# Recommender tower, one core: the first eight label chunks are loaded at other points of the schedule and into other buffers

### Which function is being tuned?

```python
E, U, C, T, N, B, K = (300, 300, 4, 8, 50, 512, 200)
P = E * (E - 1) // 2                                  # 44,850 pairs
q1 = _attn_pool(x, mask, w1, b1, w2)                  # x: (512, 50, 300), gathered
q2 = _attn_pool(x, mask, w3, b3, w4)
h = concatenate([q1, q2], axis=1) @ w5 + b5
f6 = h @ w6 + b6
g = (v @ v.T)[iu, ju]
cross = h[:, iu] * h[:, ju] * g
f7 = cross @ w7 + b7                                  # w7: (44850, 300)
out8 = concatenate([f6, f7], axis=1) @ w8 + b8
z = einsum('bu,bku->bk', out8, label_embedding)       # label_embedding: (512, 200, 300)
y = tower(concatenate([z, dense_ctx], axis=1))        # 216 -> 512 -> 256 -> 1
```

### What was edited?

Before, the eight chunks are issued one per visit, from the visit at tile 80 on (tiles 80, 82, up to 94), behind the whole attention. After it, a list gives each chunk a tile and the attention group whose sums must be done: by the kernel's own placement, chunks 0 to 3 at tiles 51, 57, 62 and 66, and chunks 4 to 7 at tiles 82, 86, 90 and 94. The order in which buffers are taken becomes `spare`, pieces 2, 3, 4, 5, 0, 1 of `stream`, `early`; a piece now begins at a row boundary of the attention's slots (302 elements each).

```diff
+SUMMED = {j: max(x for x, steps in TENSOR.items() if ("sum", j, NB - 1) in steps) for j in range(GROUPS - 3, GROUPS)}
+PREFETCH = [(SUMMED[GROUPS - 3] + 2, GROUPS - 3), (SUMMED[GROUPS - 3] + 8, GROUPS - 3),
+            (SUMMED[GROUPS - 2] + 2, GROUPS - 2), (SUMMED[GROUPS - 2] + 6, GROUPS - 2)]
+PREFETCH += [(H_AT[BT - 1] + 6 + 4 * n, GROUPS - 1) for n in range(SBUFS - len(PREFETCH))]
+
+HOMES = (7, 2, 3, 4, 5, 0, 1, 6)
...
             n = label_slot(c)[0]
-            size = LK * E
+            n, size = HOMES[n] if n < SBUFS else n, LK * E
             if n < 6:
-                return sflat[:, n * size:(n + 1) * size]
+
+                return sflat[:, n * LK * EW:n * LK * EW + size]
...
-                if earlier < later(H_AT[BT - 1], 16) <= now:
-
-                    sp.wait_ge(s_ws, NB * GROUPS)
-                    sp.wait_ge(s_hx, BT)
-                if now >= later(H_AT[BT - 1], 16) and sent < SBUFS:
+                while sent < SBUFS and PREFETCH[sent][0] <= now:
+
+                    sp.wait_ge(s_ws, NB * (PREFETCH[sent][1] + 1))
+                    if sent == SBUFS - 1:
+                        sp.wait_ge(s_hx, BT)
                     label_load(sent)
                     sent += 1
```

### What did one profiled run look like?

The page is one execution under the profiler, slowest core; times in us unless marked ns, Lnnn a source line. Parts: engine busy times, 40 slices in busy tenths (PEclk is TensorE's granted clock), DMA queues, the critical chain, the costliest instruction groups (busy, mean ns, idle before and its releaser), DMA issues.

```text
span 1097.9 us, 13339 instructions
## 1 busy us (share of the span) xinstructions
PE 930.3 (85%) x3698; PEld 685.3 (62%) x3698; DVE 711.9 (65%) x2644; ACT 593.7 (54%) x1629; POOL 320.4 (29%) x352
## 2 busy tenths in 40 slices
PE   1475989999999999969999999999999989895212
PEld 1254666777677777747777777777777667663212
DVE  4861997777885333219887843397878455679874
ACT  2633596867946414353444444553543568678543
POOL 7777747547520020020000000200002001334874
PEclk9688999999999999979999999999999999998555
DMA  8646988889644358986999995988999999998993
GB/s 267 215 113 165 344 299 292 279 301 333 205 148 136 132 155 274 401 289 253 380 375 382 378 383 190 283 338 335 350 350 359 385 412 408 409 394 343 425 427 160
DMA packets 91533, 331.32 MB, mean 302 GB/s; under 512 B 12258, under 2 KB 49324, under 8 KB 81220
## 3 DMA queue, kind: packets, MB, share of 16 engines
q1 hardware_dynamic: 78404, 296.86, 72.0%
q0 software_dynamic: 12288, 33.29, 10.3%
q10 hardware_dynamic: 768, 0.34, 0.1%
HBM read 329.45 MB, written 0.95 MB: 301 GB/s over the span
## 4 chain that ended last, share of the span: by engine, by line
PE 65%; DMA 16%; DVE 8%; POOL 5%; issue 3%; ACT 3%; SPq 0%; POOLq 0%; ACTq 0%; DVEq 0%
PE acc L1115 52%; PE xp L1073 8%; DMA raw<-in_w 8%; DMA stream<-in_lab 6%; POOL stream L632 4%; DVE room L700 3%; DVE stream L815 2%; DMA second<-h_rows 1%; PE xp L1094 1%; DVE cross L756 1%; ACT raw L901 1%; ACT xp L847 1%; PE xp L1174 1%; DVE cross L759 0%; PE acc L1130 0%
## 5 line engine op out<-in xcount | busy, mean ns | idle before, releaser
L1115 PE MATMUL acc<-raw,cross 128*128 128x300 f32 (+1 forms) x2840 | 746.9, 422 | 40.8 <-DVE cross L759 19.9
L1115 PEld LDWEIGHTS acc<-raw,cross 128*128 128x128 f32 (+1 forms) x2840 | 541.3, 192 | 232.1 <-DVE cross L759 27.3
L901 ACT ACTIVATE raw<-raw,g 128x300 f32<-128x300 f32 (+1 forms) x910 | 411.3, 532 | 271.3 <-DMA raw<-in_w 267.5
L756 DVE TENSOR_TENSOR cross<-first,second 128x640 f32<-128x640 f32 (+1 forms) x276 | 222.3, 825 | 199.4 <-PE acc L1115 110.5
L632 POOL DMA_INDIRECT stream<-in_pair,idx x200 | 202.2, 1011 | 106.2 <-issue 58.5
L815 DVE CUSTOM_DVE_ANT_0 stream<-stream,xp 128x300 f32<-128x300 f32 x497 | 196.1, 459 | 9.2 <-DMA stream<-in_lab 8.9
L652 POOL DMA_DIRECT2D room<-h_rows x40 | 27.6, 1032 | 512.6 <-DVE cross L768 429.8
L700 DVE SCALAR_TENSOR_TENSOR room<-stream,wsc 128x300 f32<-128x300 f32 x400 | 165.2, 468 | 16.2 <-DMA stream<-in_pair,idx 16.2
L1073 PE MATMUL xp<-stream,early 128*128 128x301 f32 x400 | 111.7, 430 | 10.6 <-DVE early L732 10.6
L847 ACT ACTIVATE xp<-stream 128x300 f32<-128x300 f32 x200 | 84.2, 421 | 43.1 <-DMA stream<-in_pair,idx 37.1
L1073 PEld LDWEIGHTS xp<-stream,early 128*128 128x128 f32 x400 | 78.0, 196 | 39.5 <-DVE early L732 13.0
(11 more groups left out here) (85 smaller groups left out, 316.4 us busy)
## 6 DMA issues: line engine op xcount, KB each, us to landing
raw<-in_w SPq DMA_DIRECT2D x190, 750.0 KB, 6.8
stream<-in_lab SPq DMA_DIRECT2D x56, 1500.0 KB, 10.1
early<-in_lab SPq DMA_DIRECT2D x9, 1500.0 KB, 13.1
spare<-in_lab SPq DMA_DIRECT2D x9, 1500.0 KB, 10.8
second<-h_rows SPq DMA_DIRECT2D x46, 256.0 KB
raw<-in_lab SPq DMA_DIRECT2D x4, 1500.0 KB, 25.5
second<-h_rows SPq DMA_DIRECT2D x46, 128.0 KB
stream<-in_pair,idx POOLq DMA_INDIRECT x200, 4.3
```

The lines of the kernel that those rows point to most:

```text
L756: ins = dve.tensor_tensor(cross[:, x % CR, 0:n, :], first[:, t, DG * s:DG * s + n, :], other.unsqueeze(1).broadcast_to([P, n, P]), ALU.mult)
L901: act.activation(tile, tile, ACT.Copy, scale=g[0:rows_of(u, k), DG * u + k:DG * u + k + 1])\
L1115: ins = pe.matmul(acc[:, t, 0:E], cross[0:rows, x % CR, k, :], raw[0:rows, v % RAWS, k * E:(k + 1) * E], start=False, stop=x == DONE[t] an ...
```

### How fast was the old version?

| what | value |
|---|---|
| time, median of 3 runs | 1099.52 us (1098.96 to 1099.8) |
| the profiled execution's own time | 1100.02 us |
| its span in the trace | 1097.9 us |
| TensorE (PE) busy | 930.3 us, 85% of the span |
| VectorE (DVE), ScalarE (ACT) busy | 711.9 us, 593.7 us |
| moved by DMA | 331.32 MB, mean 302 GB/s |
| `w7` blocks (`raw<-in_w`) | 190 issues of 750 KB, median 6.8 us to landing |
| chain that ended last | PE 65%, DMA 16%, DVE 8% |

### What happened to the run time?

New time over old: 0.9876, so faster.

The changed kernel takes 1086.15 us (median of four runs, 1083.37 to 1086.96), the kernel before 1099.24 us beside it (four runs). By the medians it is 13.1 us faster; the ratio of the two sets of runs is 0.9876 (that of the medians 0.9881), with a 95% interval of 0.9858 to 0.9893. The profiled execution took 1086.78 us, its span is 1084.6 us. TensorE's busy time falls from 930.3 to 921.0 us although it does the same matmuls.

What follows compares the result with a forecast made beforehand. TensorE was taken as the limit until about 460 us, then waiting for transfers in a full queue. 15.6 - 1.5 = 14 us gain; 1099.5 - 14 = 1085.5 us, plus 0.5 us for collisions: 1086 us, range 1081 to 1095.

Steps and rivals of the forecast that it cites:

- the stall to be removed: End of first batch tile: `w7` block issued at 460.88 us lands 21.67 us later, holding up ScalarE; 15.6 us lost.
- the copy of the finished accumulator: End of first batch tile: ScalarE, held up by the late `w7` block, copies the accumulator only at 484.87 us.
- 63 missing records: TensorE, 460 to 500 us: 50 and 49 records against 81 per 20 us, at 0.247 us each 15.6 us lost.
- the turn between the batch tiles: Within the 15.6 us lost: about 1.5 us for the copy and first labels, to be paid anyway (an estimate).
- The forecast term of 14 us: End of first batch tile: gain from the block landing in time and TensorE keeping its clock, 15.6 - 1.5 us.
- The prediction's sum: Queue, 424 to 461 us: eight chunks need 19 MB against 15.2 MB movable at 411 GB/s; four need 12.8 MB.
- The risk named: Early chunks hold up attention tiles, the last four still fill the queue, old stall stays: 1102 us; slower 0.04.
- The 0.5 us allowed for collisions of the last four chunks: Added to 1085.5 us for chunks that still collide, giving 1086 us.
- The later stages only shift: Later stages: paced by TensorE again at 660 us, DMA share 0.54, so the end shifts with them.
- The forecast of 13.5 us: Whole kernel: net gain of the 14 us term less 0.5 us for collisions, from 1099.5 to 1086 us.

### Why was the prediction right?

The main cause of the gain: TensorE no longer waits for the `w7` blocks at the end of the first batch tile, because the label bytes no longer crowd them in the one queue. From the end of the attention's products to VectorE's first copy of the finished tile the kernel took 83.14 us before and takes 67.43 us now. With only six of the eight label chunks cut to a tenth, at their old places, it took 67.43 us as well, and the whole kernel 1085.39 us.

- *The stall.* The prediction read the chain's 21.67 us for one `w7` block as the stall to be removed. The runs bear it out: where that landing stayed (the new buffers with the old places, 21.69 us) the time stayed, 1099.59 us; where it went, or fell to 11.26 us as with the chunks spaced out, the time fell to 1084.2 to 1086.6 us. TensorE felt it through ScalarE: in the kernel before it waited 4.9 us for a scaled block and then 4.6 us for the copy of the finished accumulator, of which the prediction had named the second. ScalarE makes that copy behind the scaling of the late block; what an earlier copy alone would give was not tried.
- *The size of the stall.* It was put at 63 missing records in 460 to 500 us, 15.6 us, less 1.5 us for the turn between the batch tiles. Both were a little off. In 500 to 520 us the kernel before left 78 records in place of 81 as well, 0.7 us, which the prediction had not read; and the turn costs about 1.0 us now (77 records in place of 81 in 480 to 500 us). That gives 15.6 + 0.7 - 1.0 = 15.3 us, against the 15.71 us by which VectorE's first copy of the finished tile comes sooner. The forecast term of 14 us was 1.7 us short.
- *What the stall was made of.* In 460 to 500 us the kernel before spent 14.99 + 15.38 = 30.37 us busy on 99 records, which at 0.247 us each take 24.5 us; so some 9.6 us of those 40 us were TensorE's waits and about 5.9 us the slower matmuls, at a mean granted clock of 0.85 and 0.81. After the change the clock is 1.00 there. Only a part of the 5.9 us lengthened the kernel: from TensorE's first matmul behind ScalarE's copy of the accumulator to VectorE's first copy it was 495.06 - 485.22 = 9.84 us and is 481.03 - 474.21 = 6.82 us, 3.0 us less. The other slow matmuls ran while the chain waited for the late block, and TensorE was idle again behind them. So of the 15.71 us some 12.7 us were the late block and 3.0 us the lower clock. The Trainium skill, on the page "TensorE: Matmul & The Clock Gate" (section "What's actually happening"), says that the clock has two levels only, 1.2 and 2.4 GHz. By that, 0.85 and 0.81 are mixtures of the two over the window; the trace agrees, in that ten matmuls behind the late copy took 4.99 us before and take 2.53 us now, so they ran at about half pace.
- *The bytes.* The prediction's sum said that from 424 to 461 us the kernel with all eight chunks in a row asks for 19 MB where 411 GB/s can move 15.2 MB, and that with four chunks fewer 12.8 MB fit. Two kernels beside the changed one bear out that the bytes asked for in this stretch decide, and not which chunks are moved: four chunks moved out and the other four in a row gave 1084.18 us, and no chunk moved into the attention but all eight spaced out behind it gave 1086.55 us. So either half of the change is enough for nearly all of the gain; the spacing alone keeps a wait of some 1.45 us, within what the runs of a kernel scatter. The new buffers and row boundaries alone gave nothing (1099.59 us). The sum does not give the delay, though: its excess of 3.8 MB is 9.2 us at 411 GB/s, while the block landed 21.67 us after its issue, 14.8 us above the median of 6.9 us after the change. The prediction did not use it for that; it took the size of the stall from the missing records.
- *No price for the early chunks.* The risk named was that they hold up tiles during the attention. In 360 to 412 us TensorE is busy for 51.95 us with and without them. The attention's products did end 1.68 us later in the profiled execution, but the same 1.68 us lay between the two kernels at an attention product at 234.88 us (236.56 us after), well before the first early chunk was issued at 316 us. From that product to the start of the last one it was 173.11 us in all six kernels profiled, with early chunks or without: the early chunks cost nothing there. The 0.5 us allowed for collisions of the last four chunks was not needed: three kernels with quite different queues (the changed one, the one with its last four chunks in a row, the one with six chunks cut to a tenth) have the same stretch of 67.43 us from the attention's last product to VectorE's first copy, in which TensorE alone sets the pace.
- *The later stages only shift.* From VectorE's first copy to the end of the span it was 1097.9 - 495.06 = 602.84 us and is 1084.6 - 481.03 = 603.57 us. In the two profiled executions the difference of the spans is thus -15.71 + 1.68 + 0.73 = -13.3 us. The forecast of 13.5 us came so close because a local gain 1.7 us larger than thought met a later start and a slightly longer rest; that is luck. What makes the rest 0.73 us longer was not tried, and it is of the size of the scatter: in the six kernels profiled the rest was 602.84 to 604.96 us, and 604.13 us in the one that kept the stall with the new buffers.

### What carries over to other kernels?

Where bulk loads share a queue with blocks that are loaded just in time, add up the bytes asked of the queue in the stretch ahead and compare them with the rate that the trace shows at full load. Here that told whether the blocks came too late (19 MB against 15.2 MB: a stretch 15.7 us longer; 12.8 MB: no stall, or 1.45 us), but not by how much: the excess divided by the rate was 9.2 us, and the late block landed 14.8 us later than the median block lands now. The length of the stall is better read from the work that the matrix engine left undone. Here it then mattered little how the sum was brought down, by moving bulk loads into an earlier stretch with a low DMA share or by spacing them out. The matmuls around such a wait may also run at a lower clock (here they took about 5.9 us more, beside 9.6 us of waits), but what counts of that is the part behind the link that ends last, here 3.0 us.

The Trainium skill's page "DMA: Bandwidth & Descriptors" (section "Rules for kernel authors") advises to issue a transfer early and to wait for it late; the trace agrees, in that four chunks of 1500 KB issued during the attention left the time to its last product at the same 173.11 us as without them.

### What did the runs show of the hardware?

The more label bytes stand in the queue, the later the `w7` blocks land, counted from their issue: the median in 420 to 482 us was 14.5 us with eight chunks in a row, 8.7 us with the eight spaced out, 6.9 and 7.1 us with four of them moved out of the stretch, and 6.1 us with six cut to a tenth. A block of 750 KB needs 1.9 us at 411 GB/s (an estimate), and the shortest landing of one in the whole trace of the kernel before was 4.0 us, so most of the 14.5 us is taken to be time behind other bytes; with fewer bytes ahead it went. In the kernel before TensorE's granted clock was 0.85 and 0.81 in the two stretches of 20 us with waits of 4.9 and 4.6 us; with the chunks spaced out it waited 1.2 us in 460 to 480 us, and the clock there was 1.00.

The 411 GB/s that the core moved in 440 to 460 us before the change lie close to the 425 GB/s that the Trainium skill's page "DMA: Bandwidth & Descriptors" (section "Bandwidth") gives for one transfer of 16 MB by a single core, issued there from GpSimd.
